# Mean of a norm's input from running sums, its statistics behind the centring

## What was changed

The scaling of the experts' sum also sums each half (`accum_out`), and ScalarE sums `X` (with the bias) ahead of the seventh of the eight activation quarters, into a new tile `xm`. The mean of the new `X` is worked out from these three sums, so each half is centred right behind its own update; the statistics of `X` come after both and serve the inverse root alone. Operations that were marked and overlapped are now linked, each behind the one before. TensorE's fillers ahead of the transposes are 14 instead of 22. Three steps of the start count on another semaphore (`selx_set` for `ident_set`).

```diff
+        xm = sb("xm", [P, 5])
...
-            busy(B[2], 22)
+            busy(B[2], 14)
...
             for i in range(2, 8):
+                if i == 6:
+                    act.wait_ge(S("xlb_ready"), 1)
+                    A(xnt[:, 0:D], X[:, :], ACT.Identity, scale=1.0 / D, accum_out=xm[:, 3:4]).then_inc(S("xlb_summed"), 1)
                 quarter(i)
...
             dve.wait_ge(S("var_ready"), 6)
-            scaled = []
-            for h in range(2):
-                scaled.append(mark(V.scalar_tensor_tensor(halves(nodes)[h], h3(B[6 + h]), mv[:, 0:1], halves(vec[:, V_LG, :])[h],
-                                                          ALU.subtract, ALU.mult)))
+            for h in range(2):
+                link(V.scalar_tensor_tensor(halves(nodes)[h], h3(B[6 + h]), mv[:, 0:1], halves(vec[:, V_LG, :])[h],
+                                            ALU.subtract, ALU.mult, accum_out=xm[:, h:h + 1]))
+            link(V.tensor_scalar(xm[:, 2:3], xm[:, 0:1], xm[:, 1:2], 1.0 / D, ALU.add, ALU.mult))
             dve.wait_ge(S("std_ready"), 6)
             link(V.reciprocal(rstd[:, :], std[:, :]))
-            dve.wait_ge(S("xlb_ready"), 1)
-            x2 = []
+            dve.wait_ge(S("xlb_summed"), 1)
+            link(V.scalar_tensor_tensor(xm[:, 4:5], xm[:, 2:3], rstd[:, 0:1], xm[:, 3:4], ALU.mult, ALU.add))
             for h in range(2):
                 xh = halves(X)[h]
-                need(scaled[h])
-                x2.append(mark(V.scalar_tensor_tensor(xh, halves(nodes)[h], rstd[:, 0:1], xh, ALU.mult, ALU.add)))
-            for h in range(2):
-                need(x2[h])
+                link(V.scalar_tensor_tensor(xh, halves(nodes)[h], rstd[:, 0:1], xh, ALU.mult, ALU.add))
+                V.tensor_scalar(halves(nodes)[h], xh, xm[:, 4:5], None, ALU.subtract).then_inc(S("xn2_ready"), 1)
+            for h in range(2):
                 stats(h, halves(X)[h])
             mean_of(7)
-            for h in range(2):
-                center(halves(nodes)[h], halves(X)[h]).then_inc(S("xn2_ready"), 1)
             inverse_root(7)
             dve.wait_ge(S("xn2_tr"), 2)
             V.tensor_copy(flat(nodT, 1), h3(B[5])).then_inc(S("xn2T1_saved"), 1)
```

More of the change, by code:

```diff
@@ L287, in _ @@
             busy(B[0], 3, selx, 2 * P)
-            pe.wait_ge(S("ident_set"), 2)
+            pe.wait_ge(S("selx_set"), 4)
             for h in range(2):
@@ L1023, in _ @@
             V.tensor_copy(flat(xnT, 1), h3(B[7])).then_inc(S("xnT1_saved"), 1)
-            dve.wait_ge(S("ident_set"), 3)
+            dve.wait_ge(S("selx_set"), 5)
             link(V.tensor_copy(iota_b[:, :], iota))
@@ L1357, in _ @@
             nc.gpsimd.memset(eps[:, :], EPS).then_inc(S("selx_set"), 1)
-            nc.gpsimd.memset(con[:, K_ONE:K_ONE + P], 1.0).then_inc(S("ident_set"), 1)
-            pool.wait_ge(S("ident_set"), 1)
+            nc.gpsimd.memset(con[:, K_ONE:K_ONE + P], 1.0).then_inc(S("selx_set"), 1)
+            pool.wait_ge(S("selx_set"), 3)
             nc.gpsimd.affine_select(ident, con[:, K_ONE:K_ONE + P], [[-1, P]], ALU.is_equal, 0.0, base=0,
-                                    channel_multiplier=1).then_inc(S("ident_set"), 1)
+                                    channel_multiplier=1).then_inc(S("selx_set"), 1)
             nc.gpsimd.memset(halfs, 0.5)
             nc.gpsimd.iota(iota, [[1, P]], base=0, channel_multiplier=0,
-                           allow_small_or_imprecise_dtypes=True).then_inc(S("ident_set"), 1)
+                           allow_small_or_imprecise_dtypes=True).then_inc(S("selx_set"), 1)
             pool.wait_ge(S("b4_free"), L_GNN + 1)
```

## What the kernel has to compute

```python
y = jnp.einsum('be,beld->bld', gate, out) + x
mu = y.mean(axis=-1, keepdims=True)
var = ((y - mu) ** 2).mean(axis=-1, keepdims=True)
ffn = (y - mu) * jax.lax.rsqrt(var + LN_EPS) * ln_g + ln_b
x = x + ffn
xn = _layernorm(x, axis=-1)          # the second layer's input
x = x + L1_gnn(xn) + L1_mix(xn)
```

## Baseline

| | |
|---|---|
| time, median of 3 runs | 344.84 us (344.54 to 344.85) |
| profiled execution | 344.28 us, its span 342.6 us |
| PE busy | 336.4 us (98%) |
| DVE busy | 139.8 us (41%) |
| ACT busy | 67.7 us (20%) |
| granted TensorE clock, mean | 0.999 |
| chain that ended last: PE, DVE | 96%, 2% |
| `L988 DVE BATCH_NORM_STATS2`, 128x384, mean | 512 ns |
| `L768 ACT ACTIVATE std`, mean | 294 ns |
| `L261 PE MATMUL B<-ring,nodT`, 128x384, mean | 486 ns |

### Profiler output for the unedited kernel

One profiled execution on the slowest core, in us unless ns is written; L12 is line 12 of the kernel. 1 busy time (PEld: TensorE's weight loads), 2 busy tenths in 40 slices (PEclk: granted clock), 3 DMA queues, 4 the chain that ended last, 5 costly groups with the idle time before them and its releaser, 6 DMA issues.

```text
span 342.6 us, 3963 instructions
## 1 busy us (share of the span) xinstructions
PE 336.4 (98%) x1554; PEld 230.0 (67%) x1554; DVE 139.8 (41%) x267; ACT 67.7 (20%) x129; POOL 5.6 (2%) x16
## 2 busy tenths in 40 slices
PE   8999999999999999999999899999999999999996
PEld 5599556655665565567796469977554556667784
DVE  3645022202220223833513669998605124042522
ACT  2201001100110012221231245342100123215133
POOL 1000000000000001000000200000000000000000
PEclk9999999999999999999999999999999999999999
DMA  7999999968796878684699899998888034000001
GB/s 245 384 350 326 421 427 419 376 222 301 259 324 218 300 267 325 232 310 174 263 373 420 336 429 426 422 416 307 313 314 300 0 115 162 0 0 0 2 0 46
DMA packets 12776, 90.14 MB, mean 263 GB/s; under 512 B 1973, under 2 KB 2613, under 8 KB 4058
## 3 DMA queue, kind: packets, MB, share of 16 engines
q1 hardware_dynamic: 12474, 89.93, 69.3%
q10 hardware_dynamic: 288, 0.02, 0.1%
HBM read 89.55 MB, written 0.39 MB: 263 GB/s over the span
## 4 chain that ended last, share of the span: by engine, by line
PE 96%; DVE 2%; DMA 1%; issue 1%; ACT 0%; DVEq 0%; ACTq 0%
PE B L261 60%; PE B L546 7%; PE B L224 4%; PE B L252 3%; PE B L718 3%; PE B L534 2%; PE B L309 2%; PE B L280 2%; PE B L729 1%; PE B L343 1%; PE B L329 1%; DVE st L988 1%; DMA X<-in_x 1%; PE B L232 1%; PE B L446 1%
## 5 line engine op out<-in xcount | busy, mean ns | idle before, releaser
L261 PE MATMUL B<-ring,nodT 128*128 128x384 f32 x216 | 72.9, 486 | 0.0
L261 PEld LDWEIGHTS B<-ring,nodT 128*128 128x128 f32 x216 | 40.1, 190 | 25.2 <-issue 1.5
L261 PE MATMUL B<-ring,zh 128*128 128x384 f32 x132 | 43.7, 487 | 0.0
L261 PEld LDWEIGHTS B<-ring,zh 128*128 128x128 f32 x132 | 24.8, 190 | 16.2
L261 PE MATMUL B<-ring,xnt 128*128 128x384 f32 x96 | 33.8, 500 | 0.0
L988 DVE BATCH_NORM_STATS2 st<-B 128x6 f32<-128x384 f32 (+1 forms) x10 | 5.1, 512 | 59.6 <-PE B L261 59.1
L261 PEld LDWEIGHTS B<-ring,xnt 128*128 128x128 f32 x96 | 18.6, 198 | 12.3 <-issue 1.2
L546 PE MATMUL B<-nodT,ring 128*128 128x128 f32 x216 | 26.4, 279 | 0.0
L546 PEld LDWEIGHTS B<-nodT,ring 128*128 128x128 f32 x216 | 25.6, 192 | 1.0 <-issue 0.5
L261 PE MATMUL B<-ring,agg 128*128 128x384 f32 x72 | 23.7, 486 | 0.0
L768 ACT ACTIVATE std<-mv,eps 128x1 f32<-128x1 f32 x8 | 2.4, 294 | 92.2 <-DVE mv L995 63.3
(11 more groups left out here) (254 smaller groups left out, 376.4 us busy)
## 6 DMA issues: line engine op xcount, KB each, us to landing
ring<-in_chunks SPq DMA_DIRECT2D x63, 1152.0 KB, 5.5
moe<-in_moe_w SPq DMA_DIRECT2D x1, 3072.0 KB, 26.4
vec<-in_vecs SPq DMA_DIRECT2D x1, 2304.0 KB, 11.3
early<-in_chunks SPq DMA_DIRECT2D x2, 1152.0 KB, 14.7
moe<-in_edge SPq DMA_DIRECT2D x1, 2048.0 KB, 14.1
moe<-in_moe_w SPq DMA_DIRECT2D x1, 1536.0 KB, 19.5
ring<-in_chunks SPq DMA_DIRECT2D x2, 576.0 KB, 5.9
zh<-in_w_edge SPq DMA_DIRECT2D x1, 768.0 KB
```

Source lines behind the costliest of these rows:

```text
L261: last = mm(bank[:, 0:HALF], lhsT[:, k, :], chunk[:, k * HALF:(k + 1) * HALF], start=start and k == 0, stop=stop and k == KT - 1)
```

## A guess before measuring

The prediction took TensorE to wait for VectorE's chain from the norm's aggregate to the transposes; 0.5 us won at the weights' start, perhaps 0.1 given back, made 0.4 to 0.5 us faster: 344.4 us, range 343.9 to 344.9.

## Measured

New time over old: 1.0059, so slower.

The changed kernel takes 345.89 us (median of 20 runs, 344.10 to 349.22) against 344.55 us (20 runs, 343.34 to 345.57). The ratio is 1.0059, 95% interval 1.004 to 1.0079: about 2.0 us slower, where 0.4 us faster was forecast. The medians lie 1.34 us apart and the means 1.98 us, because the changed kernel's runs fall into two groups and its median lies between them.

A forecast was written before the change was run, and what follows sets the result against it.

The forecast's parts named there:

- the weights start at 266.49: Second layer's first unit on TensorE: after second transposes at about 265.62, three more and fillers; 266.49 instead of 267.00, 0.5 us won.
- the strongest way to slower: Eight fillers less idle TensorE around the halves; clock falls to 1.2 GHz for six products, 347.5 us; slower overall 0.08.
- the first transposes were forecast for 264.64: TensorE's transposes of the first half, ready about 1.05 us sooner: at about 264.64 instead of 265.69.
- VectorE's new chain to the first centring: VectorE from 261.62: two linked operations, three tiny ones and one linked update, 2.55 us instead of 3.60.
- the 0.1 us that the prediction allowed for this: VectorE's copy of the second transposes, behind the statistics, ends at about 267.8 to 267.9, needed at 267.95; may give back 0.1 us.

## Afterwards

### Why the prediction was wrong

The prediction worked its sum out on VectorE, and there it came nearly true; the 2.0 us arose on TensorE and ScalarE. The main cause is TensorE's granted clock: with eight fillers fewer it fell in half of the runs, which took 2.9 us more, about 1.45 us of the mean; the old kernel with the same eight fillers cut and nothing else changed had the lower clock in ten of ten runs and took 1.6 us more. The smaller one is a copy on ScalarE that came late, about 0.53 us.

**1. A copy that was taken to follow its transposes waits in ScalarE's program order behind a root (about 0.5 us).** The prediction let the second layer's first unit start as soon as the second transposes and two fillers were done, 0.5 us sooner than before. But ScalarE, which copies the first three transposes, has the root of the second norm ahead of that copy in its program. Before the change, that root ran at 265.22 and the transposes came later, so the order cost nothing. After it, the statistics come behind both centrings, the root runs at 266.21, and the copy starts at 266.41, though its transposes had ended at 264.63, 1.8 us earlier. TensorE waits 0.90 us for it. Runs of the changed kernel at full clock take 344.93 us on average, against 344.40 for all runs before. With only the root moved behind the copy, the stage from the last down product to a fixed product of the second layer fell from 22.62 to 21.46 us (21.82 before the change), and runs at full clock to 344.18 us, 0.38 under the kernel before. The first failed step is "the weights start at 266.49", 5.74 us after the last down product: they start after 6.87 us, later than the 6.25 of before. VectorE's copy was followed to its last wait, ScalarE's was not. The Trainium skill's page "PSUM — Partial Sum Buffer", section "Engine vs sequencer instructions", says that ScalarE's queue is strictly first in, first out; the trace agrees, with a copy begun 0.20 us after the start of a root that it needs nothing from.

**2. The fillers that were cut held the granted clock (about 1.45 us of the mean).** Half of the changed kernel's 20 runs had a mean granted clock of 0.985 to 0.995 and took 347.82 us on average, 2.9 us over the other half. The prediction named this as the strongest way to slower, at 347.5 us, but put it at nothing in its sum and gave all ways to slower together a chance of 0.08, without a reason. That is the second failed step, and the one that weighs more. Its own times already held the idle time: 22 fillers took 4.91 us in the trace before, so 14 take about 3.1 (an estimate) and end near 263.7, while the first transposes were forecast for 264.64; 1.01 us of idle were measured there. That the price of 347.5 lies near the 347.82 is in part luck: single runs lost about 1.3 or 3.5 us, not 3. With the fillers cut from 22 to 14 in the old kernel and nothing else changed, all ten runs had a lower clock, the profile shows a granted clock of 0.50 (1.2 GHz) under the first products of the second layer, and the time rose by 1.6 us, to 346.11. With 22 fillers put back into the changed kernel, runs at a lower clock went from ten in twenty to two in twelve; with the root moved as well, to none in twelve. Twelve runs don't tell two from none; taken together, the changed kernels with 22 fillers had 2 low runs in 24, those with 14 had 16 in 32:

| kernel | idle of TensorE in the stage, profiled run | runs at a clock under 0.999 |
|---|---|---|
| before | 0.21 us | 2 of 27 and 2 of 17 |
| changed, 22 fillers, root behind the copy | none | 0 of 12 |
| changed, 22 fillers | 0.89 us | 2 of 12 |
| changed, root behind the copy | 1.01 + 0.44 us | 6 of 12 |
| changed | 1.01 + 0.43 + 0.90 us | 10 of 20 |
| before, 14 fillers | 1.94 us in one piece | 10 of 10 |
| changed, 2 fillers | 3.60 us in one piece | 4 of 4 |

The Trainium skill's page "TensorE: Matmul & The Clock Gate", section "What's actually happening", says that the clock has two levels, half and full, set by how busy the engine has been; the trace agrees, with stretches at 0.50 and at 1.00.

**3. What was right.** VectorE's new chain to the first centring took 2.68 us (2.55 forecast, 3.60 before). It is longer than forecast because the two new one-column operations took 0.21 and 0.22 us, not the 0.15 of the reciprocal by which they were priced; the accumulation itself cost nearly nothing, since its read of 0.08 us overlaps. VectorE's statistics behind the centring did not delay the unit: with the root behind ScalarE's copy, VectorE's copy ended at 267.36, and the unit needed it at about 267.6; the 0.1 us that the prediction allowed for this was not lost. With the root behind the copy and 22 fillers, the stage was 0.34 us shorter than before and the kernel took 343.80 us against 344.20, ratio 0.9983 (0.9968 to 0.9998): the gain of 0.4 us that had been forecast, once both obstacles are gone.

**What stays open.** No profile fell on a run of the changed kernel at a lower clock. That its low stretch lies behind this stage's idle time is concluded from the kernels with 14 and 2 fillers, where the profile shows it there. The same goes for the changed kernel with the root moved. Seven of the ten low runs of the changed kernel have a mean clock of 0.985 to 0.99, nine of the ten of the old kernel with 14 fillers 0.995. The profiles with 14 and 2 fillers, at 0.995 and 0.990, have low stretches of 3.4 and 6.8 us; so by its mean clock (an estimate) most low runs of the changed kernel have a low stretch about twice as long as the old kernel with 14 fillers, which fits their greater loss (3.5 us at 0.99, 1.3 us at 0.995, over its runs at full clock). What makes it longer was not tried; with the root moved, none of the six low runs was under 0.994. Why four of the 44 runs of the kernel before that have a clock on record lie at 0.994 or 0.995, with 0.21 us of idle in its profile, is open too.

### What to carry to other kernels

When an operation is moved back on one engine, go through the programs of the other engines for what waits for it, and look at what stands behind that wait in the same program: an in-order engine passes the delay on to work that has nothing to do with it. Fillers that nobody reads can still be worth their place: cut them only as far as the real work really moves up, and judge by many runs with the granted clock of each, because a single profile at full clock (here 344.39 us) can miss a slowdown of 2.9 us that half of the runs have.

### What the runs showed that was not expected

With idle time in short pieces the lower clock came in some runs: with 1.01 and 0.44 us, and three transposes between them, six of twelve runs had it; with one piece of 1.94 us ten of ten had it. The clock can fall later than the idle time: in the old kernel with 14 fillers, TensorE was idle until 266.44, and the granted clock was at 0.50 from 268 to 270 us, when it was fully busy again. With 2 fillers in the changed kernel it fell within the idle time, at about 263.7 us.
